# Cross-attention block on eight cores: x is loaded first, the fp16 high parts are shared out anew, the first tiles' orders are redone, and GpSimd's low parts wait for VectorE's

## The chip, the cores and the metric

The kernel runs on all eight cores of one Trainium2 chip. Each core takes one of eight batch elements and works alone. The metric is the device time in microseconds of the slowest core; the times shown are the median of three runs with their lowest and highest.

## What is computed

The reference is one transformer block: a cross-attention and a quantised feed-forward part, each added to its input.

```python
x = stable_layernorm(layernorm(x), g_in)                 # 56 rows of 128
q = x @ Wq;  k, v = split(context @ Wkv)                 # context: 1500 rows of 128
k = [null_kv[0], k];  v = [null_kv[1], v]                # 16 heads of 64, 1501 keys
attn = softmax(q k^T / 8)                                # 16 * 56 = 896 rows of 1501
x = x + stable_layernorm((attn v) @ Wo, g_out)
x = x + bitlinear(silu(bitlinear(x, w_gate)) * bitlinear(x, w_up), w_down)
```

`bitlinear` rounds its input to 8 bits by row and its weights to -1, 0 or 1.

## The kernel before, in words

Keys and values are never formed. The query of each head is multiplied by that head's key weights, so that the scores are (query times key weights) times the transposed context, and the weighted sum of the context is taken first and multiplied by the value weights afterwards. The 896 rows (head, query) are cut into seven tiles of 128 rows, and the 1501 keys into three PSUM banks of 512, 512 and 477.

Precision is kept by splitting: `ctxT` and the key-queries `qk` are split into a high part and a low part, and each bank of scores is three matmuls (hi by hi, lo by hi, hi by lo, L896 to L898 in `score_tile`). Bank 2 has one more product for the null key (L901). The probabilities are split into two fp16 halves in `halves`, and go as fp16 through a DMA transpose into `pT`, one transpose for each tile and bank.

For a tile t the stages are:

- TensorE: `score_tile(t)`, three banks.
- VectorE: `maxima(t)`, a maximum by row (L613), then `neg_max` (L624, or L628 for tiles 0 and 1, whose maxima are taken bank by bank). Below, N0 to N6 are the starts of the `neg_max` instructions of tiles 0 to 6.
- ScalarE: `exp(t, n)` (L462), over the whole tile, for tiles 0 and 6 bank by bank.
- High parts: ScalarE's `first_high_part(t)` (L471) makes bank 0's, VectorE's `high_parts(t)` (L646) those of banks 1 and 2 in one cast of 1024 elements.
- Low parts: probability minus high part. VectorE makes bank 1's (L655), GpSimd those of banks 0 and 2 (L387). For tile 0 VectorE makes banks 0 and 1.
- SyncE: one DMA transpose for each bank (L333), in the order of tiles and banks, each after its high and low part.
- TensorE: `context_sum(t)`, 36 matmuls of `ctx_parts` with `pT` (L963 to L965), after the transposes have landed. Then VectorE's `drain_attn(t)` (L680) multiplies by 1/sum, which `spread_sums` brings into place.
- Tile 6 is transposed on TensorE (`turn`, L911), not by DMA.

`score_tile(t)` may not start a bank before `exp(t - 2)` has read it. `context_sum(t)` of a tile waits for `drain_attn(t - 1)`. `drain_attn` waits for `spread_sums`. Everything is ordered by hand: each engine's block ends in a list of calls that is the order of its instructions, and semaphores hold the engines together. In the steady part TensorE's list is score tile t + 4, inverse sums, context sum t + 1; VectorE's is high parts t, low part t, inverse, drain t - 2, one sum over the FFN weights, maxima t + 2.

At the start x is loaded on ScalarE's queue, and behind it `columns`, a 128x2 tensor with g_in and the null key, 8 bytes for each partition. All other loads go on SyncE's queue: `wqk_0`, `ctxT_0` (banks 0 and 1), `wqk_1`, `ctxT_1`, `wqk_2`, ctx, and what is needed later. The layernorm of x runs on VectorE (L699 to L707), TensorE transposes it (L1007), and `xnT` (L711) multiplies it by g_in out of `columns`; `queries(0)` waits for that. `keep_warm` issues dummy matmuls on ones (L856), 22 at the start and 3 at each of two short gaps.

The context itself is scaled and split too: `square_total` and `context_square` (L601) give a scale, GpSimd's `high_context(n)` (L373) the high parts, VectorE's `low_context(n)` (L607) the low parts.

## Time and profile before

| what | value |
|---|---|
| median of 3 runs (lowest to highest) | 81.06 us (80.87 to 82.32) |
| the profiled execution's own time | 80.78 us |
| its span, slowest core (core 4) | 79.4 us |
| spans of the eight cores | 77.4 to 79.4 us |
| TensorE busy | 63.0 us (79%) |
| VectorE busy | 48.9 us (62%) |
| ScalarE busy | 31.8 us (40%) |
| GpSimd busy | 28.2 us (36%) |

The time is 1.4 us above the span: what lies around the first and the last instruction. All rows are of core 4 unless they name another core. The profile's clock of TensorE is a share of 2.4 GHz: 1.00 is 2.4 GHz and 0.50 is 1.2 GHz.

### The profile page before, as it was taken

To read this page: it belongs to the slowest core of one execution; us is meant where nothing else is said; L and a number is where in the kernel's file an instruction comes from. 1 tells how busy PE (TensorE), PEld (TensorE's weight loads), DVE (VectorE), ACT (ScalarE), POOL (GpSimd) and SP (SyncE) were. 2 spreads that over 40 slices of the span, in tenths; PEclk is the share of its full clock that TensorE was granted. 3 is DMA by queue.
4 is the path that set the end of the run, shared out by engine and by line. 5 is a ranking of instruction groups with operands and counts; after the bars stand their busy time and mean duration, and the time that the engine had idled before them with its cause. 6 is when DMAs were issued, how large, how long until landed. Compare 5 with 4: busy or idle time off the path is not lost.

```text
span 79.4 us, 1875 instructions; the slowest of 8 cores (77.4 to 79.4 us)
## 1 busy us (share of the span) xinstructions
PE 63.0 (79%) x550; PEld 51.8 (65%) x550; DVE 48.9 (62%) x122; ACT 31.8 (40%) x75; POOL 28.2 (36%) x40
## 2 busy tenths in 40 slices
PE   2973498999973895269999999599898999947650
PEld 2651476888942884167998989479687976825430
DVE  0051177287369899998589989864701066776840
ACT  0700035282499226615829386569220208004010
POOL 4202000000291992970947749280098100220000
PEclk9999555558999999995799999999999999999999
DMA  0598989993000695699196999999300000000000
GB/s 0 150 174 277 334 243 358 292 312 135 0 4 8 132 185 93 123 185 194 29 191 103 209 177 197 179 181 158 68 4 8 0 0 0 0 0 0 0 8 14
DMA packets 20669, 9.38 MB, mean 118 GB/s; under 512 B 19340, under 2 KB 19508, under 8 KB 20660
## 3 DMA queue, kind: packets, MB, share of 16 engines
q1 hardware_dynamic: 20446, 9.24, 55.1%
q8 instruction: 5, 0.08, 0.5%
q10 hardware_dynamic: 214, 0.03, 0.4%
q14 instruction: 4, 0.03, 0.2%
HBM read 4.52 MB, written 0.03 MB: 57 GB/s over the span
## 4 chain that ended last, share of the span: by engine, by line
PE 40%; DVE 28%; issue 12%; DMA 8%; ACT 5%; DVEq 1%; ACTq 1%
DVE part_neg L613 9%; DMA columns<-in_columns 8%; PE scores L896 5%; PE scores L897 4%; PE scores L898 4%; DVE halves L646 4%; DVE ctx_parts L607 3%; ACT probs L462 3%; PE scores L911 2%; PE scores L987 2%; PE attn L963 2%; PE scores L998 2%; PE attn L965 2%; PE attn L964 2%; PE attn L879 1%
## 5 line engine op out<-in xcount | busy, mean ns | idle before, releaser
L387 POOL TENSOR_TENSOR halves<-probs,halves 128x512 f16<-128x512 f32 x11 | 15.6, 1422 | 10.6 <-DVE halves L646 9.0
L462 ACT ACTIVATE probs<-scores,neg_max 128x1501 f32<-128x1501 f32 (+2 forms) x11 | 11.6, 1055 | 8.8 <-DVE neg_max L624 6.9
L963 PE MATMUL attn<-pT,ctx_parts 128*128 128x128 f16 x72 | 12.5, 219 | 3.0 <-DVE ctx_parts L607 3.0
L613 DVE TENSOR_REDUCE part_neg<-scores 128x1 f32<-128x1501 f32 (+2 forms) x11 | 12.6, 1149 | 1.6 <-PE scores L901 1.3
L856 PE MATMUL attn<-ones 128*128 128x256 bf16 x80 | 11.5, 305 | 1.5 <-DVE ones L697 1.5
L965 PE MATMUL attn<-pT,ctx_parts 128*128 128x128 f16 x72 | 12.5, 219 | 0.0
L964 PE MATMUL attn<-pT,ctx_parts 128*128 128x128 f16 x72 | 12.5, 219 | 0.0
L896 PE MATMUL scores<-ctxT_hi,qk_hi 128*128 128x512 f32 (+1 forms) x21 | 10.5, 502 | 1.0 <-DVE qk_lo L592 0.5
L856 PEld LDWEIGHTS attn<-ones 128*128 128x128 bf16 x80 | 8.4, 110 | 3.7 <-issue 1.9
L897 PE MATMUL scores<-ctxT_lo,qk_hi 128*128 128x512 f32 (+1 forms) x21 | 9.5, 453 | 0.0
L898 PE MATMUL scores<-ctxT_hi,qk_lo 128*128 128x512 f32 (+1 forms) x21 | 9.4, 450 | 0.0
L963 PEld LDWEIGHTS attn<-pT,ctx_parts 128*128 128x128 f16 x72 | 7.1, 99 | 3.5 <-issue 3.3
L964 PEld LDWEIGHTS attn<-pT,ctx_parts 128*128 128x128 f16 x72 | 7.0, 98 | 0.0
L965 PEld LDWEIGHTS attn<-pT,ctx_parts 128*128 128x128 f16 x72 | 7.0, 98 | 0.0
L896 PEld LDWEIGHTS scores<-ctxT_hi,qk_hi 128*128 128x128 f32 x21 | 4.8, 227 | 2.3 <-issue 1.6
L367 POOL TENSOR_TENSOR ctx_scale<-ctx_square,minus_half 128x1 f32<-128x1 f32 x1 | 0.6, 567 | 14.9 <-DVE ctx_square L601 14.9
L655 DVE TENSOR_TENSOR halves<-probs,halves 128x512 f16<-128x512 f32 x7 | 5.4, 769 | 0.6
L363 POOL TENSOR_TENSOR rstd<-var_eps,minus_half 56x1 f32<-56x1 f32 x3 | 1.7, 553 | 11.0 <-DVE var_eps L784 6.0
L898 PEld LDWEIGHTS scores<-ctxT_hi,qk_lo 128*128 128x128 f32 x21 | 4.8, 228 | 1.1
L897 PEld LDWEIGHTS scores<-ctxT_lo,qk_hi 128*128 128x128 f32 x21 | 4.8, 229 | 0.6
L487 ACT COPY spread<-side 128x128 f32<-128x128 f32 x7 | 1.9, 267 | 7.8 <-PE side L926 7.7
L646 DVE CAST halves<-probs 128x1024 f16<-128x1024 f32 x6 | 4.1, 691 | 0.5 <-issue 0.5
(146 smaller groups left out, 115.9 us busy)
## 6 DMA issues: line engine op xcount, KB each, us to landing
ctx<-in_ctx SPq DMA_DIRECT2D x1, 768.0 KB, 10.7
ffn<-in_ffn SPq DMA_DIRECT2D x1, 768.0 KB, 14.4
wqk<-in_wqk SPq DMA_DIRECT2D x2, 256.0 KB, 5.2
ctxT<-in_ctxT SPq DMA_DIRECT2D x1, 512.0 KB, 6.6
wqk<-in_wqk SPq DMA_DIRECT2D x1, 512.0 KB, 8.3
wv<-in_wv SPq DMA_DIRECT2D x1, 512.0 KB, 11.9
wo<-in_wo SPq DMA_DIRECT2D x1, 512.0 KB, 13.3
pT<-halves SPq DMA_TRANSPOSE x18, 3.3
```

The source lines that it names most:

```text
L387: pool.tensor_tensor(halves[:, i, b, 1, :], probs[:, t % PROBS, b * BANK:(b + 1) * BANK], halves[:, i, b, 0, :], ALU.subtract).then_inc(lo ...
L462: nc.scalar.activation(probs[:, t % PROBS, b0 * BANK:c1], score_span(t, (b0, b1)), ACT.Exp, bias=neg_max[:, t:t + 1], accum_out=part_sum[: ...
L613: dve.tensor_reduce(part_neg[:, t, n:n + 1], score_span(t, (b0, b1)), AX.X, ALU.max, negate=True).then_inc(maxima_found, 1)
L646: dve.tensor_copy(halves[:, i, 1:, 0, :], probs[:, t % PROBS, BANK:].rearrange("p (b n) -> p b n", n=BANK)).then_inc(hi_ready, 1)
L655: dve.tensor_tensor(halves[:, i, b, 1, :], probs[:, t % PROBS, b * BANK:(b + 1) * BANK], halves[:, i, b, 0, :], ALU.subtract).then_inc(vec ...
L856: nc.tensor.matmul(bank[:, 0:2 * P], warm[:, 0:P], warm, start=True, stop=True)
L896: nc.tensor.matmul(dst, qk_hi[:, rows], ctxT_hi[:, keys], start=True, stop=False)
L897: nc.tensor.matmul(dst, qk_hi[:, rows], ctxT_lo[:, keys], start=False, stop=False)
L898: last = nc.tensor.matmul(dst, qk_lo[:, rows], ctxT_hi[:, keys], start=False, stop=True)
L963: nc.tensor.matmul(dst, ctx_parts[:, 0, c, :], pT[:, b, 0, i, rows], start=(c == 0), stop=False)
L964: nc.tensor.matmul(dst, ctx_parts[:, 0, c, :], pT[:, b, 1, i, rows], start=False, stop=False)
L965: last = nc.tensor.matmul(dst, ctx_parts[:, 1, c, :], pT[:, b, 0, i, rows], start=False, stop=(c == CHUNKS - 1))
```

## The change

Four things are changed together.

1. Loads. x is the first DMA of SyncE's queue. `columns` is gone as a DMA of its own: g_in and the null key stand in the first 64 columns of a tensor `head`, whose rest is `wqk_0`, so one transfer of 128x576 brings both, and `xnT` waits for `wqk_loaded[0]`. ScalarE issues no DMA any more.
2. High parts. ScalarE's `first_high_parts(t)` makes those of banks 0 and 1 in one pass of 1024 elements (for tile 0 after the exponentials of bank 1), VectorE's `last_high_part(t)` that of bank 2, 512 elements. Low parts stay with the engines that had them.
3. GpSimd's low part of a tile t > 0 waits, besides what it waited for, for VectorE's low part of the same tile. So its bank 0 no longer runs ahead of VectorE's work on the tile.
4. Orders. On TensorE eight dummy matmuls stand behind `key_queries(0)`, the first scores stand ahead of `queries(1)`, `key_queries(2)` and `(3)` ahead of all of `score_tile(2)`, the context sum of tile 0 is split so that its bank 2 follows `score_tile(4)`, and `values_of(0)` stands ahead of `turn(6)`. VectorE's list is redone up to tile 3, ScalarE's at the start and around tile 6.

```diff
@@ -36,6 +36,8 @@
...
+COLUMNS = 64
@@ -66,7 +68,7 @@
...
-WARM, WARM_X, WARM_Q, WARM_NORM, WARM_HIDDEN = 22, 3, 3, 32, 20
+WARM, WARM_X, WARM_Q, WARM_K, WARM_NORM, WARM_HIDDEN = 22, 3, 3, 8, 32, 20
@@ -88,9 +90,10 @@
...
-        columns = sb("columns", [P, 2])
-        gin, null_key = columns[:, 0:1], columns[:, 1:2]
-        wqk = [sb(f"wqk_{n}", [P, p1 - p0, 2, P]) for n, (p0, p1) in enumerate(PIECES)]
+        head = sb("head", [P, COLUMNS + PIECES[0][1] * 2 * P])
+        gin, null_key = head[:, 0:1], head[:, 1:2]
+        wqk = [head[:, COLUMNS:].rearrange("p (k e n) -> p k e n", e=2, n=P)]
+        wqk += [sb(f"wqk_{n}", [P, p1 - p0, 2, P])[:] for n, (p0, p1) in enumerate(PIECES) if n > 0]
@@ -176,7 +179,6 @@
...
-        columns_loaded = sem("columns_loaded")
@@ -322,7 +324,7 @@
...
-                if b == 0:
+                if b < BANKS - 1:
@@ -334,10 +336,11 @@
...
+            sp.dma_start(xin[0:N, :], a["x"]).then_inc(x_loaded, 16)
...
-                sp.dma_start(wqk[n][:], a[f"wqk_{n}"]).then_inc(wqk_loaded[n], 16)
+                sp.dma_start(head[:] if n == 0 else wqk[n].rearrange("p k e n -> p (k e n)"), a[f"wqk_{n}"]).then_inc(wqk_loaded[n], 16)
...
-            sp.dma_start(wqk[2][:], a["wqk_2"]).then_inc(wqk_loaded[2], 16)
+            sp.dma_start(wqk[2].rearrange("p k e n -> p (k e n)"), a["wqk_2"]).then_inc(wqk_loaded[2], 16)
@@ -377,11 +380,13 @@
...
-                if b == 0:
-                    pool.wait_ge(pads_cleared, 1)
+                if b < BANKS - 1:
...
+                if t > 0:
+                    pool.wait_ge(vector_lo_ready, lows(VECTOR_BANKS, t, VECTOR_BANKS[t][-1]))
@@ -463,12 +468,16 @@
...
-            def first_high_part(t):
+            def first_high_parts(t):
...
-                act.wait_ge(exp_done, exps(t, 0))
+                act.wait_ge(exp_done, exps(t, 1))
...
-                    act.wait_ge(pT_landed[i][0], 16 * landings(t - HALVES))
-                nc.scalar.copy(halves[:, i, 0, 0, :], probs[:, t % PROBS, 0:BANK]).then_inc(first_hi_ready, 1)
+                    for b in range(BANKS - 1):
+                        act.wait_ge(pT_landed[i][b], 16 * landings(t - HALVES))
+                nc.scalar.copy(halves[:, i, 0:BANKS - 1, 0, :],
+                               probs[:, t % PROBS, 0:(BANKS - 1) * BANK].rearrange("p (b n) -> p b n", n=BANK)
+                               ).then_inc(first_hi_ready, 1)
@@ -492,40 +501,40 @@
                 act.wait_ge(values_filled, g + 1)
                 nc.scalar.copy(values[:, pairs, :], values_bank[:, pairs, :]).then_inc(values_ready, 1)
-            act.dma_start(xin[0:N, :], a["x"]).then_inc(x_loaded, 16)
-            act.dma_start(columns[:], a["columns"]).then_inc(columns_loaded, 16)
             act.wait_ge(constants_set, 2)
             nc.scalar.activation(scrap[:], minus_half[:], ACT.Exp)
...
             high_ctxT(1)
             high_queries(0)
+            high_ctxT(2)
             copy_queries(1)
-            high_ctxT(2)
             high_queries(1)
             sum_squares(0)
             sum_squares(1)
             exp(0, 0)
-            first_high_part(0)
             copy_queries(2)
             exp(0, 1)
+            first_high_parts(0)
             exp(0, 2)
             exp(1, 0)
-            first_high_part(1)
+            first_high_parts(1)
             high_queries(3)
             repeat_inverses(0)
             for t in range(2, TILES - 1):
                 exp(t, 0)
-                first_high_part(t)
+                first_high_parts(t)
                 repeat_inverses(t - 1)
                 copy_spread(t - 2)
-            for b in range(BANKS):
-                exp(TILES - 1, b)
+            exp(TILES - 1, 0)
+            copy_values(0)
+            exp(TILES - 1, 1)
+            exp(TILES - 1, 2)
             repeat_inverses(5)
+            turned_high(TILES - 1, 0)
             copy_spread(4)
-            for b in range(BANKS):
-                turned_high(TILES - 1, b)
-            copy_values(0)
+            turned_high(TILES - 1, 1)
+            turned_high(TILES - 1, 2)
             repeat_inverses(TILES - 1)
             copy_spread(5)
@@ -635,20 +644,18 @@
...
-            def high_parts(t):
+            def last_high_part(t):
...
-                    for b in range(1, BANKS):
-                        dve.wait_ge(pT_landed[i][b], 16 * landings(t - HALVES))
-                dve.tensor_copy(halves[:, i, 1:, 0, :],
-                                probs[:, t % PROBS, BANK:].rearrange("p (b n) -> p b n", n=BANK)).then_inc(hi_ready, 1)
+                    dve.wait_ge(pT_landed[i][BANKS - 1], 16 * landings(t - HALVES))
+                dve.tensor_copy(halves[:, i, BANKS - 1, 0, :], probs[:, t % PROBS, (BANKS - 1) * BANK:]
+                                ).then_inc(hi_ready, 1)
...
-                if b == 0:
+                if b < BANKS - 1:
@@ -706,49 +713,48 @@
             dve.wait_ge(root_done, 1)
             dve.tensor_scalar(xn, xin[0:N, :], moments[0:N, 0:1], rstd[0:N, :], ALU.subtract, ALU.mult
                               ).then_inc(xw_ready, 1)
-            dve.wait_ge(columns_loaded, 16)
+            dve.wait_ge(wqk_loaded[0], 16)
             dve.wait_ge(xT_filled, 1)
             dve.tensor_scalar(xnT[:], side[:, 0:N], gin, None, ALU.mult).then_inc(xnT_ready, 1)
             copy_queries(0)
             high_ctxT(0)
             low_ctxT(0)
             low_queries(0)
+            low_ctxT(1)
             copy_queries(1)
-            low_ctxT(1)
             low_ctxT(2)
             low_queries(1)
             maxima(0)
+            context_square()
             maximum(1, 0)
-            context_square()
             maximum(1, 1)
             low_maximum(1)
+            copy_queries(2)
             maximum(1, 2)
             row_maximum(1)
             low_part(0, 0)
-            copy_queries(2)
-            high_parts(0)
-            low_part(0, 1)
             high_queries(2)
             low_queries(2)
-            low_context(0)
+            low_part(0, 1)
+            last_high_part(0)
             sum_rows(0)
             invert_sums(0)
             maxima(2)
+            low_context(0)
             low_context(1)
-            high_parts(1)
+            low_queries(3)
+            last_high_part(1)
             low_part(1, 1)
             invert_sums(1)
             low_context(2)
-            low_queries(3)
             invert_scale()
             maxima(3)
-            drain_attn(0)
             for t in range(2, TILES - 1):
-                high_parts(t)
+                last_high_part(t)
                 low_part(t, 1)
                 invert_sums(t)
+                drain_attn(t - 2)
                 if t > 2:
-                    drain_attn(t - 2)
                     sum_weights(t - 3)
                 if t + 2 < TILES:
                     maxima(t + 2)
@@ -940,7 +946,7 @@
...
-            def context_sum(t):
+            def context_sum(t, banks=range(BANKS)):
@@ -951,7 +957,7 @@
...
-                for b in range(BANKS):
+                for b in banks:
@@ -964,7 +970,8 @@
...
-                last.then_inc(attn_ready, 1)
+                if banks[-1] == BANKS - 1:
+                    last.then_inc(attn_ready, 1)
@@ -1010,21 +1017,24 @@
...
             keep_warm(WARM_Q, attn)
             key_queries(0)
+            keep_warm(WARM_K, scores[:, 2])
+            score_tile(0, (0,))
             queries(1)
-            score_tile(0, (0,))
+            score_tile(0, (1,))
             key_queries(1)
-            score_tile(0, (1, 2))
-            score_tile(1)
+            score_tile(0, (2,))
+            score_tile(1, (0, 1))
             square_total()
+            score_tile(1, (2,))
             queries(2)
-            score_tile(2, (0, 1))
             key_queries(2)
             key_queries(3)
-            score_tile(2, (2,))
+            score_tile(2)
             score_tile(3)
-            context_sum(0)
+            context_sum(0, (0, 1))
             spread_sums(0)
             score_tile(4)
+            context_sum(0, (2,))
             spread_sums(1)
             context_sum(1)
@@ -1033,11 +1043,11 @@
...
             spread_sums(3)
             context_sum(3)
+            values_of(0)
             for b in range(BANKS):
                 turn(TILES - 1, b)
             spread_sums(4)
             context_sum(4)
-            values_of(0)
             weight_total()
             values_of(1)
@@ -1090,9 +1100,8 @@
...
-        "columns": np.stack([np.asarray(L0_xattn_g_in), np.tile(null_kv[0], 2)], axis=1),
-        **{f"wqk_{n}": wqk[:, p0:p1] for n, (p0, p1) in enumerate(PIECES)},
+        **{f"wqk_{n}": wqk[:, p0:p1].reshape(P, -1) for n, (p0, p1) in enumerate(PIECES)},
@@ -1100,6 +1109,9 @@
...
+    columns = np.zeros((P, COLUMNS), f32)
+    columns[:, 0], columns[:, 1] = np.asarray(L0_xattn_g_in), np.tile(null_kv[0], 2)
+    shared["wqk_0"] = np.concatenate([columns, shared["wqk_0"]], axis=1)
```

The rows below are instructions in the order of one engine, without times: line, operation, what it writes and reads, shape. First VectorE between the `neg_max` of tile 1 and that of tile 2, as it stood; L655 is a low part, L581 the copy of the queries' third piece, L646 high parts, L607 a low context part, L613 the maximum of tile 2:

```order
L655 TENSOR_TENSOR halves<-probs,halves 128x512
L581 TENSOR_SCALAR q<-side 64x4x56
L646 CAST halves<-probs 128x2x512
L655 TENSOR_TENSOR halves<-probs,halves 128x512
L587 CAST qk_hi<-attn 128x112
L592 TENSOR_TENSOR qk_lo<-attn,qk_hi 128x112
L607 SCALAR_TENSOR_TENSOR ctx_parts<-ctx,ctx_scale,ctx_parts 128x512
L665 TENSOR_REDUCE row_sum<-part_sum 128x1
L673 RECIPROCAL inv_sum<-row_sum 128x1
L613 TENSOR_REDUCE part_neg<-scores 128x1
L624 TENSOR_SCALAR neg_max<-part_neg 128x1
```

and as it stands now (L662 low part, L653 high part, L622 maximum, L616 low context, L601 low key-queries):

```order
L662 TENSOR_TENSOR halves<-probs,halves 128x512
L596 CAST qk_hi<-attn 128x112
L601 TENSOR_TENSOR qk_lo<-attn,qk_hi 128x112
L662 TENSOR_TENSOR halves<-probs,halves 128x512
L653 CAST halves<-probs 128x512
L672 TENSOR_REDUCE row_sum<-part_sum 128x1
L680 RECIPROCAL inv_sum<-row_sum 128x1
L622 TENSOR_REDUCE part_neg<-scores 128x1
L633 TENSOR_SCALAR neg_max<-part_neg 128x1
L616 SCALAR_TENSOR_TENSOR ctx_parts<-ctx,ctx_scale,ctx_parts 128x512 x2
L601 TENSOR_TENSOR qk_lo<-side,qk_hi 128x336
```

The copy of the queries and the first low context part have left the stretch; the high part has shrunk from 2x512 to 512 and moved behind the second low part. The low context parts follow N2 as a pair.

TensorE, from the first `queries` on, as it stood (L865 queries, L856 dummies, L879 key-queries, L896 to L898 scores):

```order
L879 MATMUL attn<-q,wqk 128x112 x2
L865 MATMUL scores<-xnT,wqk 128x56 x2
L896 MATMUL scores<-ctxT_hi,qk_hi 128x512
L897 MATMUL scores<-ctxT_lo,qk_hi 128x512
L898 MATMUL scores<-ctxT_hi,qk_lo 128x512
L879 MATMUL side<-q,wqk 128x112 x2
L896 MATMUL scores<-ctxT_hi,qk_hi 128x512
L897 MATMUL scores<-ctxT_lo,qk_hi 128x512
```

and now (L871, L862, L885, L902 to L904):

```order
L885 MATMUL attn<-q,head 128x112 x2
L862 MATMUL scores<-ones 128x256 x8
L902 MATMUL scores<-ctxT_hi,qk_hi 128x512
L903 MATMUL scores<-ctxT_lo,qk_hi 128x512
L904 MATMUL scores<-ctxT_hi,qk_lo 128x512
L871 MATMUL scores<-xnT,wqk 128x56 x2
L902 MATMUL scores<-ctxT_hi,qk_hi 128x512
L903 MATMUL scores<-ctxT_lo,qk_hi 128x512
```

Eight dummies stand where the second piece's queries stood; these follow the first bank of scores.

GpSimd from the low part of tile 1, bank 0, on, as it stood, with the semaphores that each waits for (L387 low part, L393 the null key's probability):

```order
L387 TENSOR_TENSOR halves<-probs,halves 128x512 [waits exp_done,pads_cleared,first_hi_ready]
L387 TENSOR_TENSOR halves<-probs,halves 128x512 [waits exp_done,hi_ready]
L393 TENSOR_TENSOR null_prob<-probs,inv_sum 128x1 [waits exp_done,inv_ready]
L387 TENSOR_TENSOR halves<-probs,halves 128x512 [waits exp_done,pads_cleared,first_hi_ready]
L387 TENSOR_TENSOR halves<-probs,halves 128x512 [waits exp_done,hi_ready]
```

and now (L392 and L398):

```order
L392 TENSOR_TENSOR halves<-probs,halves 128x512 [waits exp_done,first_hi_ready,vector_lo_ready]
L392 TENSOR_TENSOR halves<-probs,halves 128x512 [waits exp_done,hi_ready,vector_lo_ready]
L398 TENSOR_TENSOR null_prob<-probs,inv_sum 128x1 [waits exp_done,inv_ready]
L392 TENSOR_TENSOR halves<-probs,halves 128x512 [waits exp_done,first_hi_ready,vector_lo_ready]
L392 TENSOR_TENSOR halves<-probs,halves 128x512 [waits exp_done,hi_ready,vector_lo_ready]
```

Nothing moved on this engine; each low part has `vector_lo_ready` among its waits.

## Rows read from the trace of the kernel before

**Rows 1.** Chain of waits: start us, us, what.
```profile
1.74 6.53 DMA columns<-in_columns
8.44 0.29 DVE xnT L711
...
48.21 1.73 DVE part_neg L613
```

**Rows 2.** Timeline, VectorE, to 21 us: start us, us, line, operation, [idle before].
```profile
4.28 0.28 DVE L699 BATCH_NORM_STATS2 stats<-xin 56x6 f32<-56x128 f32 x1 [2.96 <-DMA xin<-in_x]
...
10.49 0.43 DVE L569 CAST ctxT_hi<-ctxT 128x512 fp32r<-128x512 f32 x1
...
15.91 0.39 DVE L592 TENSOR_TENSOR qk_lo<-side,qk_hi 128x224 fp32r<-128x224 f32 x1 [1.53 <-ACT qk_hi L450]
...
19.02 0.21 DVE L628 TENSOR_SCALAR neg_max<-part_neg,low_neg 128x1 f32<-128x1 f32 x1 [0.18 <-DVE part_neg L613]
...
21.05 0.16 DVE L601 TENSOR_SCALAR ctx_square<-attn 128x1 f32<-128x1 f32 x1 [1.20 <-PE attn L933]
```

**Rows 3.** Timeline, TensorE: the transpose of x.
```profile
6.95 0.24 PE L1007 MATMUL side<-identity,xw 56*128 56x56 f32 x1 [1.39 <-DVE xw L707]
```

**Rows 4.** The page, DMA issues: size, median us from issue to landing.
```profile
ctxT<-in_ctxT SPq DMA_DIRECT2D x1, 512.0 KB, 6.6
```

**Rows 5.** Windows: stretch, length, busy per engine (PE first), PEclk, DMA share, GB/s.
```profile
4.60:8.00 3.40, 1.63 (x13) 0.94 (x10) 1.08 (x5) 0.00 (x0) 0.68 (x2) 1.00 0.97 210
8.10:18.20 10.10, 8.88 (x31) 7.51 (x32) 5.36 (x13) 3.85 (x10) 0.00 (x0) 0.50 0.99 309
21.70:25.10 3.40, 1.86 (x8) 0.94 (x7) 2.70 (x6) 3.13 (x7) 2.26 (x3) 1.00 0.02 7
31.90:35.30 3.40, 1.27 (x21) 1.10 (x19) 3.40 (x6) 1.23 (x4) 3.34 (x3) 1.00 0.82 143
35.30:38.80 3.50, 3.50 (x10) 2.78 (x10) 2.76 (x6) 2.37 (x5) 1.17 (x1) 0.51 0.78 146
39.20:50.10 10.90, 10.90 (x134) 10.11 (x133) 10.05 (x16) 6.28 (x15) 7.21 (x9) 1.00 1.03 170
41.20:43.50 2.30, 2.30 (x16) 1.95 (x14) 2.05 (x5) 1.91 (x3) 1.25 (x1) 1.00 1.11 102
```

**Rows 6.** Timeline, VectorE, 23 to 50 us.
```profile
23.42 1.22 DVE L655 TENSOR_TENSOR halves<-probs,halves 128x512 f16<-128x512 f32 x1
...
30.26 0.15 DVE L624 TENSOR_SCALAR neg_max<-part_neg 128x1 f32<-128x1 f32 x1
...
30.36 0.75 DVE L607 SCALAR_TENSOR_TENSOR ctx_parts<-ctx,ctx_scale,ctx_parts 128x512 f16<-128x512 f32 x1
...
32.50 1.57 DVE L607 SCALAR_TENSOR_TENSOR ctx_parts<-ctx,ctx_scale,ctx_parts 128x512 f16<-128x512 f32 x1
...
50.04 0.15 DVE L624 TENSOR_SCALAR neg_max<-part_neg 128x1 f32<-128x1 f32 x1
```

**Rows 7.** Timeline, GpSimd: a low part alone, and one beside VectorE's.
```profile
39.40 1.16 POOL L387 TENSOR_TENSOR halves<-probs,halves 128x512 f16<-128x512 f32 x1
...
42.25 1.62 POOL L387 TENSOR_TENSOR halves<-probs,halves 128x512 f16<-128x512 f32 x1 [1.69 <-DVE halves L646]
```

**Rows 8.** The page, groups of VectorE: xcount | busy, mean ns of one | idle before.
```profile
L655 DVE TENSOR_TENSOR halves<-probs,halves 128x512 f16<-128x512 f32 x7 | 5.4, 769 | 0.6
...
L646 DVE CAST halves<-probs 128x1024 f16<-128x1024 f32 x6 | 4.1, 691 | 0.5 <-issue 0.5
```

**Rows 9.** Groups by form, ScalarE: a high part (512), and a pass over 1024 elements.
```profile
L471 ACT CAST halves<-probs 128x512 f16<-128x512 f32 x6 | 3.7, 620 | 0.7
...
L437 ACT ACTIVATE squares<-ctxT 128x1024 f32<-128x1024 f32 x1 | 1.1, 1063 | 0.0
```

**Rows 10.** The instructions of L333, the transposes.
```profile
DMA to landing us min/median/max: 3.1/3.3/5.3
```

**Rows 11.** Timeline, SyncE's queue from 44.8 us.
```profile
44.82 4.06 SPq L333 DMA_TRANSPOSE pT<-halves  x3
```

## The prediction

> **What bounds the kernel now.** I read the chain of waits first, then the windows, then the timelines of VectorE and GpSimd. All sums are on core 4 and against its own execution: span 79.4 us, time 80.78 us, 0.28 us below the median of 81.06 us.
>
> The start hangs on a DMA. The chain sits 6.53 us on the small transfer `columns`, and `xnT` starts at 8.44 us [rows 1], though TensorE had transposed x by 6.95 + 0.24 = 7.19 us [rows 3] and x itself was there by 4.28 us [rows 2]. Then comes a stretch in which TensorE works at 0.50 of its clock: 8.88 us busy out of 10.10, from 8.1 to 18.2 us [rows 5]. N0 (the `neg_max` of tile 0) falls at 19.02 us and `context_square` idles 1.20 us for TensorE [rows 2].
>
> The middle hangs on VectorE. Between N1 and N2 it has no gap, and it is slowed twice by GpSimd: a low part takes 1.22 us where the six others average (5.4 - 1.22)/6 = 0.70, and a low context part takes 1.57 us where its neighbour takes 0.75 [rows 6, 8]. N2 is at 30.26 us, 11.24 us after N0. TensorE meanwhile starves: 1.27 us busy of 3.40 from 31.9 us on, and in the next stretch its clock is 0.51 [rows 5].
>
> From 39.2 to 50.1 us TensorE (10.90 of 10.90 us) and VectorE (10.05) are both full [rows 5]. Each tile takes about 4.5 us. A score tile is 2.3 us [rows 5]; the 10.9 us hold two of them, three context sums and some 0.5 us of spreads, so a context sum is (10.9 - 4.6 - 0.5)/3 = 1.9 us and one bank of it 0.65. The transposes are nearly as full: three are issued in 4.06 us, 1.4 us apart [rows 11]. N6 is at 50.04 us [rows 6], and what follows it, 29.3 us, is little touched by the change.
>
> So I sum in three parts: to N0, N0 to N6, and the rest.
>
> **To N0.** `columns` disappears as a transfer of 128 tiny rows. `xnT` then waits for the transpose, 7.19 + 0.1 = 7.3 us, unless x lands earlier too. x was first on ScalarE's queue and is now first on SyncE's, ahead of the large loads instead of beside them. No row gives its price alone; between nothing and 0.9 us earlier, I take 0.4, nearer to the row at hand: `xnT` at 6.9 us, 1.5 us earlier. `head` is not late: `wqk_0` was not waited for, and one eighth more bytes do not change that.
>
> What is late next is `ctxT_0`. It was the second transfer of its queue, issued at about 1.5 us, and took 6.6 us [rows 4], so it landed at 8.1; behind x and a larger `head` I take 8.65. After it come VectorE's cast of 0.43 us [rows 2], a low part of 0.70, and the low key-queries of 0.39: the first scores can start at about 10.3 us. The eight dummies end before that if the clock is full, and cost 0.6 us if it is half.
>
> TensorE's clock is the larger question. From 4.6 to 8.0 us TensorE was busy 1.63 us and then fell to 0.50. With `xnT` at 6.9 us the four products of `queries(0)`, about 1 us, fall in this stretch as well: 2.6 us busy. In the stretch from 21.7 us it was busy 1.86 and kept its 1.00 [rows 5]. So I expect it to stay at full clock here, with the dummies covering the gap behind `key_queries(0)`. From 10.3 us: two banks of scores at 2.3/3 = 0.77 us, two sets of small products at an estimated 0.5 each, and the split of the key-queries with its two hand-overs, 0.7: the second low key-queries start at 13.3 us. From there N0 took 19.02 - 15.91 = 3.11 us [rows 2]; it stays. N0 comes at 16.4 us, 2.6 us earlier. Bounds: 1.3 us earlier if the clock is half until about 14 us, 3.4 if x and `ctxT_0` land at their earliest.
>
> **N0 to N2** (11.24 us before). Gone: the idle 1.20 us at `context_square`; the first low context part, which moves behind N2, 0.75 plus some 0.2 of its meeting with GpSimd; the collision of tile 0's low part, 1.22 - 0.70 = 0.52; the smaller high part, 0.69 - 0.43 = 0.26; and 0.4 of `copy_queries(2)`, which now lies in a gap. Added: VectorE waits about 0.3 us for ScalarE's pass over 1024 elements, which costs 1.06 us by the nearest row [rows 9] against 0.62 for 512, and starts only after the second exponential. Sum -3.0: N2 = N0 + 8.25. Where the first high parts come later still, each 0.1 us is 0.1 us here; the bounds are -3.3 and -2.2.
>
> **N2 to N6** (50.04 - 30.26 = 19.78 us before). Here something is lost. After N2 VectorE does two low context parts (1.5), the low key-queries (0.5), the cast (0.43) and its low part of tile 1 (0.70): with gaps it ends at N2 + 3.3. Only now may GpSimd begin bank 0 of tile 1, which before was long done: 1.16 us alone [rows 7]. What queues behind that low part: GpSimd's own bank 2 and `null_prob`, SyncE's three transposes, which go in order, and behind them `context_sum(1)` on TensorE. Landing takes 3.3 us [rows 10], two more follow at 1.4: the last lands at N2 + 3.3 + 1.16 + 3.3 + 2.8 = N2 + 10.6, its bank ends at + 11.2, then score tile 5 (2.3), the maximum (1.73, [rows 1]): N5 = N2 + 15.4. Meanwhile N3 = N2 + 6.8: the third low context part still meets GpSimd (1.57 before, [rows 6]). L655 of tile 2 ends at N2 + 8.1, its last transpose lands 7.3 later, context sum, score tile 6, maximum: N6 = N2 + 20.1. That is +0.3. What is saved by the cast (0.26 per tile) and the shorter GpSimd (1.16 instead of 1.62 for bank 2) disappears, since TensorE is as full.
>
> TensorE's clock again: between score tile 4 (ends N2 + 4.9) and the last bank of `context_sum(1)` (starts N2 + 10.6) it has some 1.6 us of work in 5.7 us. Before, 1.27 us in 3.4 was followed by the half clock, in which score tile 4 took 3.8 us instead of 2.3. Now score tile 5 should pay the same, 1.5 us; of this 0.1 is hidden. So N6 = N2 + 21.5, +1.7. Bounds: +0.3 and +3.5.
>
> The lock between the two engines: the low part that began at 23.42 us beside GpSimd's work took 1.22 instead of 0.70, and GpSimd's takes 1.62 instead of 1.16 when VectorE's begins first [rows 6 to 8]. The Trainium skill (SBUF — State Buffer, "Who interferes with whom") says that a VectorE instruction with two SBUF inputs, or a cast in the mode that uses two ports, and a GpSimd instruction exclude each other, and that the second to issue waits for the whole of the first. The trace agrees for the two-input ones; no cast overlaps here, so for the cast no run shows it. By it the new wait would be a danger as well: it lines up 2.5 us of GpSimd behind every low part, and the next tile's cast comes after 2.9. That is a rival below.
>
> **The rest.** Behind score tile 6 `values_of(0)` fills TensorE's wait for the exponentials (about 0.7 us saved later), while ScalarE's `copy_values(0)` now stands between two exponentials of tile 6 and delays `turn` by up to 0.6. I take 0, bounds -0.7 and +0.6.
>
> **Sum.** -2.6 - 3.0 + 1.7 = -3.9 on 80.78: 76.9 us. To this 0.28 for the median, and 0.1 because another core may now be the slowest: 77.3 us.
>
> **Rivals.**
> A. TensorE is spared the half clock in the middle. For: the start's gain moves every stretch. Against: it is idler than before. Then -5.5: 75.7 us. Chance 0.22.
> B. The clock falls early as well, at the start (+1.3), or behind N0, where TensorE has nothing between `queries(2)` and `key_queries(2)` for 2.2 us and score tile 2 would then be 0.8 late. Both: 79.4 us. For: two small gaps are enough to spoil either. Chance 0.20, half of it within 2%.
> C. Slower: GpSimd's wait starves TensorE. A transpose lands 5.3 us after its issue at worst, not 3.3 [rows 10]. If that holds where `context_sum(1)` and then `context_sum(4)` wait, each loses 2.0 us, and the second idle stretch brings a second half clock of 1.5: 77.3 + 5.5 = 82.8 us. It decides once the three transposes land more than 11 us after VectorE's low part instead of 7.3. Against: the median is 3.3. Chance 0.06.
> D. The start gains nothing, as x lands later behind its new queue or `ctxT_0` slips by 2 us more: 77.3 + 2.6 = 79.9 us. Chance 0.05.
> E. GpSimd's pair reaches into the next cast, up to 0.5 us on tiles 3 to 5, as TensorE hides the rest: 78.8 us. Chance 0.05. This is what the page's rule gives for the cast.
>
> My forecast has 0.42. Range 75.2 to 79.7 us: below A's price lies its better start, above B's lies D. About 2% is what a measurement of this kernel can tell from no change, 79.4 to 82.7 us. Faster: 0.42 + 0.22 + 0.05 + 0.12 of B and D = 0.81; within 2%: 0.14; slower: 0.05.
>
> **What would show it.** Right: `xnT` near 6.9 us with no wait for a load; clock 1.00 throughout from 4.6 to about 20 us; N0 near 16.4, N2 near 24.6, N6 near 46.2; a stretch of half clock after 31 us; TensorE waiting for transposes ahead of `context_sum(1)` and nowhere before. Wrong: `xnT` after 8 us, N0 after 18, TensorE waiting for transposes at every tile, or N6 - N2 over 23 us.

## The result, and the profile after

The changed kernel takes 78.52 us (median of 4 runs, 78.45 to 78.7); the kernel before, in the same session, 81.09 us (80.87 to 82.32). The ratio is 0.970, 95% interval 0.967 to 0.972: faster, and 1.2 us above the 77.3 us predicted. The slowest core of the profiled execution is core 4 again, span 76.8 us instead of 79.4; the others lie between 75.4 and 76.1 us. In some executions the cores of a die show a lower granted clock and a longer time, whatever the kernel; the ratios leave these out, and two of the kernels below (old_loads and before_wait) had nearly no others and so have no ratio.

From the page of the changed kernel, shares of the chain that ended last by engine and by line, then groups of instructions:

```profile
PE 24%; DVE 22%; DMA 19%; SPq 13%; issue 11%; POOL 4%; ACT 2%; DVEq 1%; POOLq 0%; ACTq 0%
...
L392 POOL TENSOR_TENSOR halves<-probs,halves 128x512 f16<-128x512 f32 x11 | 13.0, 1201 | 16.8 <-DVE halves L662 13.6
L969 PE MATMUL attn<-pT,ctx_parts 128*128 128x128 f16 x72 | 12.7, 219 | 5.0 <-DMA pT<-halves 4.1
...
L478 ACT CAST halves<-probs 128x1024 f16<-128x1024 f32 x6 | 6.3, 1046 | 0.8 <-ACT probs L467 0.6
...
L662 DVE TENSOR_TENSOR halves<-probs,halves 128x512 f16<-128x512 f32 x7 | 4.8, 684 | 0.3 <-ACT halves L478 0.3
```

GpSimd idled 13.6 us for VectorE's low parts, and TensorE 4.1 us ahead of context sums for transposes, which it did not do before (on core 4 no such wait, on one other core 0.2 us). In exchange VectorE's low parts average 0.68 us, none of them held up (0.77 before, with one of 1.22 [rows 6, 8]).

VectorE's timeline, changed kernel, core 4 (columns as in [rows 2]):

```profile
2.95 0.29 DVE L706 BATCH_NORM_STATS2 stats<-xin 56x6 f32<-56x128 f32 x1 [1.63 <-DMA xin<-in_x]
...
5.98 0.28 DVE L718 TENSOR_SCALAR xnT<-side,head 128x56 f32<-128x56 f32 x1 [0.49 <-PE side L1014]
...
8.01 0.43 DVE L578 CAST ctxT_hi<-ctxT 128x512 fp32r<-128x512 f32 x1 [0.45 <-DMA ctxT<-in_ctxT]
...
15.59 0.21 DVE L637 TENSOR_SCALAR neg_max<-part_neg,low_neg 128x1 f32<-128x1 f32 x1 [0.18 <-DVE part_neg L622]
...
17.81 0.40 DVE L590 TENSOR_SCALAR q<-side 64x224 f32<-64x224 f32 x1
...
23.45 1.72 DVE L622 TENSOR_REDUCE part_neg<-scores 128x1 f32<-128x1501 f32 x1 [1.32 <-PE scores L907]
25.27 0.15 DVE L633 TENSOR_SCALAR neg_max<-part_neg 128x1 f32<-128x1 f32 x1
...
27.46 0.69 DVE L662 TENSOR_TENSOR halves<-probs,halves 128x512 f16<-128x512 f32 x1
...
28.14 0.73 DVE L616 SCALAR_TENSOR_TENSOR ctx_parts<-ctx,ctx_scale,ctx_parts 128x512 f16<-128x512 f32 x1
...
30.67 0.15 DVE L633 TENSOR_SCALAR neg_max<-part_neg 128x1 f32<-128x1 f32 x1
...
39.36 1.72 DVE L622 TENSOR_REDUCE part_neg<-scores 128x1 f32<-128x1501 f32 x1 [1.25 <-PE scores L907]
41.19 0.15 DVE L633 TENSOR_SCALAR neg_max<-part_neg 128x1 f32<-128x1 f32 x1
...
46.97 0.15 DVE L633 TENSOR_SCALAR neg_max<-part_neg 128x1 f32<-128x1 f32 x1
```

The `neg_max` rows are N0 15.59, N2 25.27, N3 30.67, N5 41.19 and N6 46.97 us. Against [rows 2, 6] the gain is 3.4 us at N0, 5.0 at N2 and 3.1 at N6: won at the start, part of it given back in the middle. Core 4 is the extreme one at N0, because it was the latest core before: the median of the eight cores gains 1.8 us at N0 (17.82 to 16.04), 5.0 at N2 (29.32 to 24.37) and 2.7 at N6 (49.09 to 46.35). The windows, columns as in [rows 5]:

```profile
4.60:8.00 3.40, 2.88 (x22) 1.93 (x20) 0.89 (x3) 0.26 (x2) 0.57 (x2) 1.00 0.88 260
8.10:18.20 10.10, 8.59 (x54) 7.07 (x52) 7.77 (x17) 5.26 (x14) 2.04 (x3) 1.00 0.99 308
18.30:21.70 3.40, 3.24 (x12) 2.98 (x13) 2.80 (x7) 3.26 (x6) 0.47 (x1) 0.53 0.11 36
31.90:35.30 3.40, 1.32 (x21) 1.21 (x22) 3.19 (x7) 3.20 (x7) 2.62 (x3) 1.00 0.99 184
```

The stretch from 8.1 us, granted 0.50 before, is now at 1.00. The half clock comes at 18.3 us instead, behind this idle time of TensorE (0.53 is the mean of the stretch; 0.50 is 1.2 GHz):

```profile
18.46 0.72 PE L885 MATMUL attn<-q,wqk 128*128 128x112 f32 x2 [1.20 <-DVE q L590]
```

The same idle time stands on all eight cores (1.17 to 1.20 us), but only cores 0, 3 and 4 lose clock behind it (0.59, 0.73 and 0.53 in that stretch); the other five are granted 1.00.

What holds the middle is the chain that ended last, from GpSimd's first low part of tile 1 on (start us, us, what):

```profile
28.30 1.61 POOL halves L392
29.97 1.23 SPq L335
31.35 1.25 SPq L335
32.75 1.26 SPq L335
34.15 1.25 SPq L335
35.54 5.47 DMA pT<-halves
41.01 0.14 issue
41.15 0.22 PE attn L969
```

VectorE's low part of tile 1 (27.46 us) releases GpSimd, GpSimd releases SyncE, and from 29.97 us SyncE's transposes of tiles 1 and 2 run nose to tail. The second one of tile 2 lands at 41.01 us, and `context_sum(2)` waits for it, 0.95 us. Most of TensorE's wait stands earlier, 2.7 us in three pieces ahead of the banks of `context_sum(1)`, and the last 0.47 us ahead of `context_sum(5)`. Before, the first transpose of tile 1 landed at 33.48 us, 3.2 us behind N2; now it lands at 33.23 us, 8.0 us behind N2.

### The profile page after: what moved, and what is told of

It reads as the page before. It is cut to its first block, busy times and chain, and to the rows that moved or that the text cites. A ratio compares the mean times of both kernels' runs of the same rounds, so it can differ in the third digit from the quotient of the medians.

```text
span 76.8 us, 1897 instructions; the slowest of 8 cores (75.4 to 76.8 us)
## 1 busy us (share of the span) xinstructions
PE 61.3 (80%) x558; PEld 49.8 (65%) x558; DVE 45.8 (60%) x122; ACT 34.2 (45%) x75; POOL 25.1 (33%) x40
## 3 DMA queue, kind: packets, MB, share of 16 engines
q1 hardware_dynamic: 20516, 9.30, 59.9%
## 4 chain that ended last, share of the span: by engine, by line
PE 24%; DVE 22%; DMA 19%; SPq 13%; issue 11%; POOL 4%; ACT 2%; DVEq 1%; POOLq 0%; ACTq 0%
DMA pT<-halves 11%; SPq L335 11%; DVE part_neg L622 8%; DMA ctxT<-in_ctxT 8%; POOL halves L392 4%; PE scores L902 3%; PE scores L904 3%; PE scores L903 3%; PE side L885 2%; DVE halves L662 2%; PE scores L1005 2%; PE attn L969 1%; DVE qk_lo L601 1%; PE scores L969 1%; PE scores L994 1%
## 5 line engine op out<-in xcount | busy, mean ns | idle before, releaser
L392 POOL TENSOR_TENSOR halves<-probs,halves 128x512 f16<-128x512 f32 x11 | 13.0, 1201 | 16.8 <-DVE halves L662 13.6
L969 PE MATMUL attn<-pT,ctx_parts 128*128 128x128 f16 x72 | 12.7, 219 | 5.0 <-DMA pT<-halves 4.1
L622 DVE TENSOR_REDUCE part_neg<-scores 128x1 f32<-128x1501 f32 (+2 forms) x11 | 12.4, 1146 | 3.9 <-PE scores L907 3.8
L971 PE MATMUL attn<-pT,ctx_parts 128*128 128x128 f16 x72 | 12.7, 219 | 0.0
L970 PE MATMUL attn<-pT,ctx_parts 128*128 128x128 f16 x72 | 12.7, 219 | 0.0
L862 PE MATMUL attn<-ones 128*128 128x256 bf16 x80 | 11.2, 301 | 1.5 <-DVE ones L704 1.5
L862 PEld LDWEIGHTS attn<-ones 128*128 128x128 bf16 x80 | 8.4, 109 | 3.6 <-issue 1.9
L902 PE MATMUL scores<-ctxT_hi,qk_hi 128*128 128x512 f32 (+1 forms) x21 | 9.4, 449 | 0.6 <-DVE qk_lo L601 0.5
L904 PE MATMUL scores<-ctxT_hi,qk_lo 128*128 128x512 f32 (+1 forms) x21 | 8.4, 399 | 0.0
L903 PE MATMUL scores<-ctxT_lo,qk_hi 128*128 128x512 f32 (+1 forms) x21 | 8.4, 399 | 0.0
L478 ACT CAST halves<-probs 128x1024 f16<-128x1024 f32 x6 | 6.3, 1046 | 0.8 <-ACT probs L467 0.6
L687 DVE SCALAR_TENSOR_TENSOR attnT<-attn,inv_ctx,spread 128x128 f32<-128x128 f32 x6 | 2.1, 342 | 6.3 <-PE attn L971 6.3
L902 PEld LDWEIGHTS scores<-ctxT_hi,qk_hi 128*128 128x128 f32 x21 | 4.2, 202 | 1.6 <-issue 0.9
L662 DVE TENSOR_TENSOR halves<-probs,halves 128x512 f16<-128x512 f32 x7 | 4.8, 684 | 0.3 <-ACT halves L478 0.3
L904 PEld LDWEIGHTS scores<-ctxT_hi,qk_lo 128*128 128x128 f32 x21 | 4.1, 195 | 0.9
```

The costliest lines, as they stand in the source:

```text
L392: pool.tensor_tensor(halves[:, i, b, 1, :], probs[:, t % PROBS, b * BANK:(b + 1) * BANK], halves[:, i, b, 0, :], ALU.subtract).then_inc(lo ...
L622: dve.tensor_reduce(part_neg[:, t, n:n + 1], score_span(t, (b0, b1)), AX.X, ALU.max, negate=True).then_inc(maxima_found, 1)
L662: dve.tensor_tensor(halves[:, i, b, 1, :], probs[:, t % PROBS, b * BANK:(b + 1) * BANK], halves[:, i, b, 0, :], ALU.subtract).then_inc(vec ...
L862: nc.tensor.matmul(bank[:, 0:2 * P], warm[:, 0:P], warm, start=True, stop=True)
L902: nc.tensor.matmul(dst, qk_hi[:, rows], ctxT_hi[:, keys], start=True, stop=False)
L903: nc.tensor.matmul(dst, qk_hi[:, rows], ctxT_lo[:, keys], start=False, stop=False)
```

## The experiments

Times and ratios are of whole runs; the ratio is to the kernel before in the same session. The other columns are of the slowest core of one profiled execution: "tile 2" is the last landing of a transpose of tile 2, "tile 5" that of tile 5, and "wait" is the time that TensorE spent for transposes.

| kernel | us | ratio to before, 95% | N2 | N5 | N6 | tile 2 | tile 5 | wait |
|---|---|---|---|---|---|---|---|---|
| changed | 78.52 | 0.970 (0.967-0.972) | 25.27 | 41.19 | 46.97 | 41.87 | 56.83 | 4.1 |
| no_wait | 76.03 | 0.938 (0.931-0.944) | 24.39 | 40.87 | 45.35 | 39.59 | 52.51 | none |
| wait_bank2 | 75.33 | 0.928 (0.923-0.932) | 25.86 | 39.51 | 45.00 | 39.89 | 52.58 | 0.8 |
| wait_tile1 | 77.83 | 0.964 (0.956-0.973) | 25.30 | 41.16 | 47.17 | 42.06 | 55.52 | 3.7 |
| wait_rest | 78.87 | 0.978 (0.969-0.988) | 25.39 | 39.71 | 48.44 | 41.76 | 57.01 | 2.3 |
| early_low | 78.58 | 0.970 (0.965-0.975) | 27.36 | 41.92 | 47.60 | 42.48 | 56.98 | 1.1 |
| drain_early | 76.37 | 0.941 (0.936-0.946) | 25.51 | 39.91 | 45.63 | 40.52 | 54.17 | 1.3 |
| old_tail | 75.87 | 0.940 (0.934-0.946) | 25.76 | 39.40 | 44.55 | 39.46 | 52.26 | 0.5 |
| before_loads | 77.31 | 0.954 (0.948-0.960) | 25.14 | 40.41 | 45.39 | 40.27 | 54.13 | 0.3 |
| loads_high | 76.15 | 0.943 (0.936-0.951) | 26.51 | 40.24 | 44.97 | 39.87 | 53.00 | 0.3 |
| no_dummies | 79.44 | 0.985 (0.972-0.998) | 27.19 | 43.07 | 48.29 | 43.18 | 57.78 | 3.5 |

**no_wait**: the changed kernel without GpSimd's new wait.

```diff
-                if t > 0:
-
-                    pool.wait_ge(vector_lo_ready, lows(VECTOR_BANKS, t, VECTOR_BANKS[t][-1]))
```

> The changed kernel without GpSimd's wait for VectorE's low part. Theory (the transposes bound the middle): in the changed kernel they run back to back, 1.4 us apart, from the first one of tile 1, and that one is held back by the wait. Without it bank 0 of tile 1 goes some 4 us earlier, and the next one, which waits for VectorE's own low part, 1.7 us earlier; N6 moves 1.4 to 1.7 us earlier: 77.0 us, ratio 0.950. Rival (the wait pays for itself by keeping the two engines apart): VectorE's two-input operations are blocked again by up to 1.2 us each at tiles 1 to 3, and the time is 78.5 to 79.5 us, ratio 0.970 to 0.982.

It gains 2.5 us, where 1.5 were expected, and TensorE waits for no transpose on its slowest core. So the wait costs. But it also spares something. Without it, in VectorE's timeline:

```profile
26.25 0.97 DVE L650 CAST halves<-probs 128x512 f16<-128x512 f32 x1
...
27.82 1.57 DVE L613 SCALAR_TENSOR_TENSOR ctx_parts<-ctx,ctx_scale,ctx_parts 128x512 f16<-128x512 f32 x1
...
34.69 1.40 DVE L650 CAST halves<-probs 128x512 f16<-128x512 f32 x1
```

and in GpSimd's:

```profile
25.25 1.68 POOL L389 TENSOR_TENSOR halves<-probs,halves 128x512 f16<-128x512 f32 x1
...
34.65 1.16 POOL L389 TENSOR_TENSOR halves<-probs,halves 128x512 f16<-128x512 f32 x1 [1.10 <-ACT halves L475]
```

A cast of 0.42 us takes 0.97 and 1.40 us and ends 0.28 to 0.29 us behind GpSimd's instruction (27.22 against 26.93, 36.09 against 35.81); a low context part takes 1.57 us where the changed kernel has 0.73. From N2 to N3 all eight cores of this run take 6.2 us or more, those of the changed kernel about 5.4.

**wait_bank2**: the wait ahead of GpSimd's second bank alone, so that its first bank starts early again.

```diff
-                if t > 0:
+                if t > 0 and b == BANKS - 1:
```

> The changed kernel, in which only GpSimd's low part of bank 2 waits for VectorE's low part; bank 0 is free. Theory (what costs is bank 0 held back, since the transposes go in order and its is the first): as without the wait, 75.8 to 76.6 us, ratio 0.935 to 0.947. Rival (what costs is the sum of both GpSimd passes behind VectorE's): half of it comes back, 77.0 to 77.5 us.

The best kernel of the study, 75.33 us, 4.1% below the changed one, and below what its theory gave. N2 to N3 is 5.39 us, as with the full wait (low context part 0.73 us), and N4 to N5 is 4.84 us instead of 7.24. One cast is still held up, 1.25 us at tile 3, and on core 0 also the one of tile 1, 0.97 us. Against no_wait the intervals overlap, by 0.001: that the second wait gains something is likely, not shown. Core by core the gain is not even: on core 0, which has the full clock throughout in both kernels and N0 at 16.04 and 16.05 us, N6 is 0.8 us earlier (43.87 against 44.63 us); on core 5, half clock from 18.4 or 18.5 us in both, it is 0.5 us later (44.41 against 43.89).

**wait_tile1** and **wait_rest**: the wait on tile 1 alone, and on the tiles behind it alone.

```diff
-                if t > 0:
+                if t == 1:
```

```diff
-                if t > 0:
+                if t > 1:
```

> The changed kernel with GpSimd's wait on tile 1 alone (both of its banks); tiles 2 to 5 start without it. The full wait gives 78.5 us, none 76.0. Theory: the cost sits at tile 1, whose GpSimd banks were done long before VectorE's low part of it and whose transposes then start some 3 us later: 77.8 to 78.5 us, with tile 1's landings at 33 to 36 us after the start. Rival: the cost is spread over tiles 1 to 5 at about 0.5 us each: 76.3 to 76.8 us.

> The changed kernel with GpSimd's wait on tiles 2 to 5 and none on tile 1. Theory (the cost sits at tile 1): 75.8 to 76.4 us, tile 1's landings at 31 to 33 us. Rival (spread over the tiles): 77.8 to 78.3 us. If both this and the version with the wait on tile 1 alone are near 76, the cost needs the two together: late transposes of tile 1 that the later tiles can't catch up with.

wait_tile1 falls where its theory put it, wait_rest far from its theory: in the ratios the first has four fifths of the cost (0.964 between 0.938 and 0.970) and the second all of it (0.978; its interval overlaps that of the full wait). Neither side had expected that either half costs almost everything. With tile 1 alone N5 is late, as in the changed kernel, since the transposes of tile 1 land until 36.06 us and those of tile 2 stand behind them (last landing 42.06 us). Without it tile 1 lands by 32.90 us, but now tile 2's must wait for VectorE's low part of tile 2. wait_rest, the chain that ended last:

```profile
36.37 1.18 POOL halves L392
...
37.61 4.16 DMA pT<-halves
```

and its windows:

```profile
38.40:41.80 3.40, 1.15 (x18) 0.83 (x15) 2.46 (x5) 2.05 (x5) 1.02 (x3) 1.00 0.81 157
42.60:45.80 3.20, 3.20 (x11) 2.55 (x10) 0.94 (x2) 0.67 (x2) 1.00 (x2) 0.50 1.01 192
```

The last landing of tile 2 is 41.76 us all the same; TensorE idles there and falls to half clock, and N5 to N6 takes 8.73 us (4.5 to 8.9 on the eight cores). So the price is not a sum over tiles: whichever tile waits, the last transpose of tile 2 lands late. In the table's column it is at 41.76 us or later for every kernel that waits with both banks, and at 40.52 or earlier for every other; the medians of eight cores stand likewise, 41.2 us or later against 40.2 or earlier. That this landing is the whole price is argued, not shown: a part of it lies behind N6, as the last table shows.

**early_low**: the rival that VectorE's place of the low part, not the wait, is at fault. The high part, low part and inverse of tile 1 stand ahead of the maximum of tile 2; the wait stays.

```diff
             invert_sums(0)
+            last_high_part(1)
+            low_part(1, 1)
+            invert_sums(1)
             maxima(2)
```

> The changed kernel with VectorE's high and low part of tile 1 (and its inverse sum) ahead of the maximum of tile 2 instead of behind two low context parts; the wait stays. Theory (the transposes bound the middle): the first transpose of tile 1 can be issued near 25 us instead of 30, the chain of transposes ends 4 us earlier, TensorE becomes the bound at 4.5 us a tile: 74.5 to 75.5 us, ratio 0.92 to 0.93. Rival (VectorE or TensorE bounds the middle anyway): N2 comes 0.5 to 1 us later and nothing is won: 78.5 to 79.5 us.

Tile 1 lands 3 us earlier than in the changed kernel (32.86 us), yet the time stays: the theory missed by 3 us. The moved work is held up by GpSimd:

```profile
22.86 1.26 DVE L653 CAST halves<-probs 128x512 f16<-128x512 f32 x1
24.04 1.52 DVE L662 TENSOR_TENSOR halves<-probs,halves 128x512 f16<-128x512 f32 x1
```

that is 0.84 + 0.84 us more than alone, so N2 comes 2.1 us later (1.2 us of moved work and 1.7 of hold-up, less what fills the idle time), and tile 2's first transpose, which waits for its own low part, lands at 40.06 us. SyncE issued no transpose between 29.70 and 34.64 us: here the arrival of work counts, not the queue's pace alone. As the low part was moved and held up at once, this run does not clear its place of all blame; it shows that an earlier place gains nothing while the wait stays.

**drain_early**: no_wait with `drain_attn(0)` back behind `maxima(3)`.

```diff
             maxima(3)
+            drain_attn(0)
             for t in range(2, TILES - 1):
...
-                drain_attn(t - 2)
                 if t > 2:
+                    drain_attn(t - 2)
```

> The changed kernel without the wait, and with the drain of tile 0 back to where it stood before, right behind the maximum of tile 3. Without the wait TensorE stands 2.3 us at context_sum(1) for that drain. Theory (that wait is what ends last now): the drain comes 1.2 us earlier, TensorE idles less and may keep its clock: 74.6 to 75.4 us, ratio 0.92 to 0.93. Rival (the maxima and the transposes end last): the maximum is held up by the drain, 76.0 to 76.5 us.

76.37 against 76.03 us, intervals overlapping: no difference to be told, and the theory's gain of 1 us is not there.

**before_loads**: the kernel before with the new loads only (x first on SyncE's queue, the columns in front of `wqk_0`).

```diff
+            sp.dma_start(xin[0:N, :], a["x"]).then_inc(x_loaded, 16)
...
-            act.dma_start(xin[0:N, :], a["x"]).then_inc(x_loaded, 16)
-            act.dma_start(columns[:], a["columns"]).then_inc(columns_loaded, 16)
...
-            dve.wait_ge(columns_loaded, 16)
+            dve.wait_ge(wqk_loaded[0], 16)
```

> The kernel before with nothing but the new loads: x first, g_in and the null key beside the first weights. Theory (the start passes through): xnT at 6.7 us, and the clock stays full through the first stretch; N0 2 us earlier, all else the same: 78.8 to 79.3 us, ratio 0.972 to 0.978. Rival (without the dummies and the new order TensorE falls to half clock again behind the first key-queries): only the 1.3 us of the cores whose xnT was latest: 79.8 to 80.3 us, ratio 0.985 to 0.99.

77.31 us: the loads alone bring 4.6%, more than the whole change. That is more than either side had expected. `xnT` starts at 6.19 us on its slowest core, and the clock holds, without a dummy behind the key-queries, on all eight cores:

```profile
8.10:18.20 10.10, 8.60 (x50) 7.22 (x51) 7.85 (x18) 6.35 (x16) 1.83 (x3) 1.00 0.99 314
```

N0 is earlier than in the changed kernel, 14.80 us against 15.59 (medians of eight cores 14.64 and 16.04). The first scores start at the same time on core 1 of both (10.27 and 10.26 us), but in the old order the low key-queries of the second piece come earlier, since `queries(1)` does not wait behind a bank of scores:

```profile
12.17 0.39 DVE L591 TENSOR_TENSOR qk_lo<-side,qk_hi 128x224 fp32r<-128x224 f32 x1 [0.44 <-ACT qk_hi L451]
```

in before_loads, and in the changed kernel, core 1:

```profile
13.42 0.39 DVE L601 TENSOR_TENSOR qk_lo<-side,qk_hi 128x224 fp32r<-128x224 f32 x1 [0.77 <-ACT qk_hi L455]
```

**loads_high**: before_loads and the new sharing of the high parts.

```diff
-                nc.scalar.copy(halves[:, i, 0, 0, :], probs[:, t % PROBS, 0:BANK]).then_inc(first_hi_ready, 1)
+                nc.scalar.copy(halves[:, i, 0:BANKS - 1, 0, :],
...
-                dve.tensor_copy(halves[:, i, 1:, 0, :],
+                dve.tensor_copy(halves[:, i, BANKS - 1, 0, :], probs[:, t % PROBS, (BANKS - 1) * BANK:]
```

> The kernel before with the new loads and the new sharing of the high parts (ScalarE two banks, VectorE one), all orders as before. The loads alone gave 77.31 us. Theory: the new sharing by itself is worth nothing, since the 0.26 us that VectorE saves in its cast is paid back as a wait for ScalarE's longer pass: 77.0 to 77.6 us, and the redone orders then hold the remaining 1.6% of the version without GpSimd's wait (76.03 us). Rival: the smaller cast is the gain, on all six tiles: 76.0 to 76.5 us. Second rival: the high parts come later and nothing makes up for it: above 78 us.

76.15 us, on the rival's side; but the two intervals overlap, so of the 1.0% only the sign is likely. Between it and no_wait, which has the redone orders as well, 0.6% are left, also inside the intervals.

**old_tail**: wait_bank2 with the last tile's order as before (`copy_values(0)` behind the turned parts as well).

```diff
-            values_of(0)
             for b in range(BANKS):
                 turn(TILES - 1, b)
             spread_sums(4)
             context_sum(4)
+            values_of(0)
```

> The best version so far (wait ahead of GpSimd's second bank alone, 75.33 us) with the order of the last tile as before the change: values_of(0) behind turn(6) on TensorE, copy_values(0) behind the last exponential and the turned parts on ScalarE. The prediction took this part of the change at 0 with bounds of 0.7 us gained and 0.6 lost. Theory: 75.0 to 75.6 us, no difference to be told. Rival: the new tail hides 0.7 us of TensorE's work, so this version is slower: 75.9 to 76.2 us.

75.87 us, ratio 0.940 against 0.928, and the intervals don't touch: between theory and rival and nearer to the rival: the new tail is worth about 0.5 us by the medians of the times. From N6 to the end of the span every core takes 29.5 to 29.7 us here, and 28.6 to 29.0 with the new tail.

**no_dummies**: the changed kernel without the eight dummies behind `key_queries(0)`.

```diff
-            keep_warm(WARM_K, scores[:, 2])
```

> The changed kernel without the eight dummy matmuls behind the first key-queries. Theory: TensorE then idles some 1.5 us between 8.3 and 9.8 us and its clock falls to half on most cores, N0 1.0 to 1.5 us later: 79.5 to 80.0 us. Rival: x being early keeps the clock by itself: 78.4 to 78.6 us, the dummies are without effect. Beside that: TensorE's instructions are 16 fewer, so that if the transposes' stalls come from the fetch of TensorE's instructions, they move a little later in the program (some 1 us).

79.44 us. The windows of its slowest core, before and behind the place where they stood:

```profile
8.10:10.10 2.00, 0.81 (x6) 0.52 (x4) 1.70 (x5) 1.13 (x3) 0.00 (x0) 1.00 1.01 338
10.30:13.60 3.30, 3.30 (x10) 2.82 (x11) 1.26 (x3) 0.77 (x2) 0.00 (x0) 0.50 0.98 310
```

N0 is at 17.49 us, 1.9 later. On five cores (1, 2, 4, 5, 6) the second stretch is at 0.50 to 0.64; on cores 0, 3 and 7 it is at 1.00 and N0 comes at 15.2 to 15.8 us, no later than with the dummies. So the dummies hold the clock on five cores of eight, and only this order needs them, in which `queries(1)` no longer fills the place: before_loads has none and holds 1.00. The interval ends at 0.998, so that against the kernel before even the gain is small, and it touches that of the changed kernel at 0.972.

**old_loads**: the changed kernel with x and the columns back on ScalarE's queue, the edit of before_loads reversed. **before_wait**: the kernel before with the wait only:

```diff
+                if t > 0:
+                    pool.wait_ge(vector_lo_ready, lows(VECTOR_BANKS, t, VECTOR_BANKS[t][-1]))
```

> The changed kernel with the loads of before: x and columns on ScalarE's queue. Theory (the start passes through to the end): xnT goes back to 7.5 to 8.6 us, N0 1.5 to 2.5 us later, and all behind it: 80.5 to 81.0 us, ratio 0.993 to 0.999. Rival (the start is hidden by ctxT_0 and by the transposes): only what is beyond ctxT_0's landing shows, under 1 us: 79.0 to 79.5 us.

> The kernel before with nothing but the new wait: each GpSimd low part of a tile t > 0 waits for VectorE's low part of that tile. Theory (the wait delays the transposes, whatever stands around it): tile 1's first low part moves from 29.2 to 32.5 us, its last transpose lands near 39.7 instead of 37.4, and N5 and N6 are 2 us later: 82.8 to 83.5 us, ratio 1.02 to 1.03. Rival (the wait is dear only in the changed order, where VectorE's low part of tile 1 comes late): 81 us, ratio 0.995 to 1.01.

Both (80.46 us, 79.07 to 81.59; 84.87 us, 81.95 to 87.53) have no ratio, so their times decide nothing: whether the wait alone would make the kernel before slower stays open. What can be read: with the old loads `xnT` starts at 6.89 to 8.05 us and N0 at 16.2 to 19.4, over the eight cores; on core 5 of before_wait, TensorE waits 2.6 us for transposes and N2 to N6 takes 20.65 us instead of the 19.78 of the kernel before. Both point the way of the other runs.

The stretches of the main kernels, medians of the eight cores of one profiled execution each, in us:

| kernel | N0 | N0 to N2 | N2 to N6 | N6 to end |
|---|---|---|---|---|
| before | 17.82 | 11.55 | 19.77 | 29.34 |
| before_loads | 14.64 | 10.34 | 19.86 | 29.67 |
| loads_high | 14.53 | 10.15 | 18.82 | 29.70 |
| no_wait | 15.64 | 9.00 | 19.82 | 28.75 |
| wait_bank2 | 15.85 | 9.66 | 19.11 | 28.76 |
| changed | 16.04 | 8.33 | 21.64 | 29.63 |

The loads bring N0 3.2 us forward. The new sharing takes 1.0 us off the middle. From loads_high to no_wait, which adds the redone orders, the start loses 1.1 us and wins it back up to N2, the middle loses 1.0 us and the new tail wins 0.95: of all the new orders, only the tail's has a gain that shows. The full wait then adds 1.8 us in the middle and 0.9 behind N6. How N0 to N2 differs among the last three kernels (8.33 to 9.66) goes by how many cores lost their clock behind the idle time, and is not a gain of the wait.

## Why the prediction came out as it did

The direction and the range held; several of the steps did not, and on core 4 they cancelled in part (-0.8, +1.4, +0.2 and +0.5 us against the forecast).

*To N0* (predicted -2.6 us, measured -3.4). The mechanism was right: `xnT` no longer waits for a load, `ctxT_0` is late next, the clock stays at 1.00. The term "x earlier" was mis-sized: x's statistics start at 2.95 us instead of 4.28, 1.3 us earlier where 0.4 was taken between bounds of 0 and 0.9; the upper bound was too low. But what moved N0 is two other terms. `ctxT_0` landed at about 8.0 us (VectorE's cast of it starts at 8.01), not 8.65, so that the first scores start at 9.80 and not 10.3; and from the second low key-queries (12.96 us) N0 took 2.63 us, not the 3.11 that were read from a stretch at half clock. The gain of 3.4 us is core 4's own, as it had been the latest core; the median core gains 1.8. On five cores `xnT` starts at 6.72 us and no earlier, though x is normalised by 5.7 at the latest: TensorE transposes it only at 6.25, when its 22 dummies of the start are done. There the dummies, and no load, hold `xnT`. That the loads alone bring 4.6% (before_loads) makes this step, with the clock that it saves, more than the change's whole net gain, and of it the redone order gives more than 1 us of N0 back.

*N0 to N2* (predicted 8.25, measured 9.68 on core 4). The step that failed is that the clock is 1.00 to about 20 us: core 4 ran into rival B's second part. `copy_queries(2)`, moved behind two banks of tile 1's maximum, leaves TensorE without work for 1.20 us; the half clock follows, and VectorE idles 1.32 us ahead of the maximum of tile 2. On the five cores that were spared (1, 2, 5, 6, 7), after the same idle time, the stretch takes 8.3 us, as predicted; what decides between the cores is not known. The prediction priced this mishap at 0.8 us "late" in tile 2's scores, where it costs 1.4 us, and gave it too small a chance: three of eight cores have it here, seven of eight in wait_bank2.

*N2 to N6* (predicted 21.5, measured 21.70). Nearly the right number from the wrong terms. Of the +1.7 the prediction put +1.4 on a half clock in the middle and +0.3 on GpSimd's wait. Core 4 had no half clock there and lost 1.9 us. The six cores that had it between 33.8 and 37.3 us (1, 2, 3, 5, 6, 7, granted 0.51 to 0.59) took 21.02 to 22.05 us, the two without (0 and 4) 21.09 and 21.70: it costs some tenths, not 1.4 us. A likely reason, not tested by itself, is that with the transposes late the slower clock falls where TensorE would be waiting anyway. The term that was mis-sized is the wait: taking it out gains 2.5 us, about two thirds of it in the middle. The landings themselves were forecast well (the last transpose of tile 1 at N2 + 10.6 us, measured + 10.8), and so was TensorE's wait ahead of `context_sum(1)`. The wait was worked out against the kernel before, where the middle was already slowed by VectorE's meetings with GpSimd, and not against the kernel that the other edits make. And N2 to N3, taken as 6.8 us since "the third low context part still meets GpSimd", took 5.40: the wait removes that meeting, which the prediction had overlooked. Benefit (0.9 to 1.4 us by N2 to N3, against no_wait) and price came with one edit, and only the placing of it (wait_bank2) tells them apart. Rival A (no half clock in the middle) was summed as -5.5 us; by the prediction's own terms it is -2.6 - 3.0 + 0.3 = -5.3, which changes nothing here. Rival C had the price's mechanism, though at 5.5 us and as a loss for the whole change; one landing of 5.47 us does hold up `context_sum(2)`.

*The pair reaching into the next cast* (rival E) did not occur: with the full wait the casts take 0.42 to 0.46 us. The lock itself does bind casts, as no_wait and early_low show, each held until 0.28 to 0.29 us behind GpSimd. That is what the Trainium skill (SBUF — State Buffer, "Who interferes with whom") says of a cast that runs in a mode that uses two ports; the trace of before could not show it, these two runs do.

*The rest* (predicted 0, measured +0.5 on core 4, +0.3 by the medians). Here two terms work against each other: the new tail takes 0.9 us off this stretch (old_tail), and the wait puts 0.9 us on it, since the last transpose of tile 5, at 56.83 us, is 9.9 us behind N6 where wait_bank2 has 7.6. The prediction looked for the wait's price only up to N6.

What stays open: how the 1.6% between before_loads and no_wait divide into sharing and orders (by the stretches above the sharing and the tail hold them, but the intervals of the times overlap), what decides which core loses its clock behind the 1.2 us of idle time, and how much of the 1.0% between no_wait and wait_bank2 is the wait's and how much lies in where the clock falls and where the long landings hit.

## What to carry over

Price an added wait against the kernel that the other edits make, and follow it down every in-order queue behind it: here GpSimd waits from 28 us on, SyncE's transposes follow, and TensorE pays until 41. Try a wait that avoids a collision before the colliding instruction alone; put before both banks it cost 2.5 us, before the second alone nothing. And when a change bundles edits, test each one alone, as a good start (4.6% from two small loads) hides a bad middle, and read all cores: the slowest one is not the typical one.

## What the hardware showed that was not expected

Twice in the changed kernel's execution, on every core, two to four transposes in a row take 4.0 to 5.9 us to land instead of 3.3, at different times on different cores. On core 4 they are those issued from 34.2 to 37.0 us (4.4, 5.5 and 4.9 us) and at 49.7 and 51.1 us (4.6 and 4.5 us). The transfers of 37.4 to 40.0 us:

```profile
DMA packets 579, 0.16 MB, mean 62 GB/s; under 512 B 578, under 2 KB 578, under 8 KB 578
...
q8 instruction: 1, 0.02, 4.8%
...
pT<-halves SPq DMA_TRANSPOSE x1, 4.9
```

and those of 34 to 37 us:

```profile
DMA packets 2257, 0.57 MB, mean 190 GB/s; under 512 B 2256, under 2 KB 2256, under 8 KB 2256
...
q14 instruction: 1, 0.01, 2.7%
```

A fetch of instructions in queue 8 (16 KB, one packet that took 2.0 us from 37.5 us on) coincides with a fall of the transposes' rate from 190 to 62 GB/s. A smaller one in queue 14 (8 KB, 1.3 us) had begun at 36.9 us. A second one in queue 8, at 50.8 us, took 1.6 us and falls beside the first two transposes of tile 5. Queue 8 has three more fetches, at 18.9, 59.9 and 70.2 us, when no transpose is in flight. The fetch near 37 us stands at the same place of TensorE's list on all eight cores (its 483rd to 493rd instruction, matmuls and weight loads counted), the one near 50 us does not (723rd to 795th). In wait_rest, core 0, the transposes beside queue 8's fetch at 34.7 us (0.9 us) land after 3.2 us, and the long ones (4.2 us) stand beside queue 14's at 37.4 us (1.5 us). So neither queue alone goes with every long landing. This is a coincidence in the records of the kernels looked at, also of the one before (41.0 and 54.5 us there); no run here moved a fetch by itself, so it is not shown that a fetch is what stops the transposes, and it may as well be that a fetch is slow because something else stops both.
